# Uneven placement of the next step's max products over the turns of an attention step

**Profiler page.** One profiled execution on the slowest core, in us unless ns is written; L12 is line 12 of the kernel. 1 busy time (PEld: TensorE's weight loads), 2 busy tenths in 40 slices (PEclk: granted clock), 3 DMA queues, 4 the chain that ended last, 5 costly groups with the idle time before them and its releaser, 6 DMA issues.

```text
span 1330.1 us, 25484 instructions
## 1 busy us (share of the span) xinstructions
PE 1229.5 (92%) x8927; PEld 635.5 (48%) x8927; DVE 1039.8 (78%) x2290; ACT 871.5 (66%) x1054; POOL 618.5 (47%) x355
## 2 busy tenths in 40 slices
PE   7859989999999999979999978999999999998987
PEld 4535634444544545535666541344444444445543
DVE  4317889999999994259999858888888888885776
ACT  2316756676677667546777356398898898985513
POOL 2212203223364040008999418277777777776600
PEclk9979989999999999998999985599999999998998
DMA  5688887676565521103666679053443443400000
GB/s 157 222 245 271 260 237 154 160 185 141 141 155 119 97 38 67 40 1 125 194 212 213 181 199 207 1 96 71 94 94 71 96 93 71 97 1 25 1 0 17
DMA packets 102125, 161.26 MB, mean 121 GB/s; under 512 B 9680, under 2 KB 58576, under 8 KB 101504
## 3 DMA queue, kind: packets, MB, share of 16 engines
q1 hardware_dynamic: 100528, 158.40, 46.9%
q10 hardware_dynamic: 1488, 1.42, 0.4%
HBM read 114.60 MB, written 45.18 MB: 120 GB/s over the span
## 4 chain that ended last, share of the span: by engine, by line
PE 72%; DVE 9%; issue 7%; ACT 5%; SPq 3%; DMA 2%; POOL 1%; POOLq 0%; ACTq 0%; DVEq 0%
PE PS L605 17%; PE PS L558 16%; PE PS L589 15%; PE PS L306 6%; PE PS L315 6%; PE PS L1011 2%; ACT Pz L727 2%; DVE Pz L648 1%; PE PS L582 1%; SPq L294 1%; PE PS L437 1%; ACT Pz L725 1%; SPq L495 1%; PE PS L872 1%; DMA Pz<-in_ctxT 1%
## 5 line engine op out<-in xcount | busy, mean ns | idle before, releaser
L727 ACT ACTIVATE Pz<-PS 128x1024 f32<-128x1024 f32 x488 | 475.9, 1021 | 162.2 <-PE PS L589 156.8
L558 PE MATMUL PS<-Kz,Qz 96*128 96x512 bf16 x1024 | 371.1, 403 | 23.7 <-DMA Qz<-q_parts 10.6
L648 DVE CUSTOM_DVE_ANT_0 Pz<-PS,Tz 128x512 bf16<-128x512 f32 x512 | 334.3, 690 | 50.3 <-PE PS L558 48.7
L745 POOL TENSOR_TENSOR Pz<-Pz 128x1024 int32<-128x1024 int32 x128 | 303.4, 2371 | 129.6 <-ACT Pz L727 129.2
L589 PE MATMUL PS<-Qz,Kz 99*128 99x256 bf16 x2048 | 316.0, 275 | 9.9 <-ACT Pz L725 3.0
L645 DVE TENSOR_REDUCE mx<-PS 128x1 f32<-128x512 f32 x448 | 289.6, 687 | 13.9 <-PE PS L558 13.3
L605 PE MATMUL PS<-Pz,Vz 128*17 128x256 f32 x4096 | 272.9, 384 | 2.6 <-POOL Pz L745 2.4
L589 PEld LDWEIGHTS PS<-Qz,Kz 99*128 99x128 bf16 x2048 | 189.8, 98 | 130.1 <-issue 41.9
L558 PEld LDWEIGHTS PS<-Kz,Qz 96*128 96x128 bf16 x1024 | 99.7, 98 | 185.7 <-DVE mx L648 74.3
L605 PEld LDWEIGHTS PS<-Pz,Vz 128*17 128x17 f32 x4096 | 94.4, 97 | 145.1 <-issue 77.4
L384 POOL TENSOR_TENSOR Pz<-Pz 128x512 bf16<-128x512 f32 x64 | 73.3, 1163 | 140.8 <-ACT Pz L346 140.7
(11 more groups left out here) (226 smaller groups left out, 1332.6 us busy)
## 6 DMA issues: line engine op xcount, KB each, us to landing
k_parts<-Pz SPq DMA_DIRECT2D x192, 128.0 KB
Kz<-k_parts SPq DMA_DIRECT2D x64, 384.0 KB, 4.8
v_ones<-Pz SPq DMA_DIRECT2D x32, 544.0 KB, 5.0
Vz<-v_ones SPq DMA_DIRECT2D x64, 272.0 KB, 6.1
Pz<-in_ctxT SPq DMA_DIRECT2D x32, 512.0 KB, 4.0
Kz<-k_parts SPq DMA_DIRECT2D x64, 256.0 KB, 5.6
Kz<-k_parts SPq DMA_DIRECT2D x64, 128.0 KB, 5.9
Pz<-in_mask_pieces SPq DMA_DIRECT2D x16, 512.0 KB, 7.0
```

What stands on the lines that cost most here:

```text
L558: e.matmul(PS[:, unit_bank(L, k, u) if bank is None else bank, :], Qz[0:ROWS, o:o + 128], Kz[b][0:ROWS, hh, c * CH:c * CH + CH], start=Tru ...
L648: e.tensor_tensor_reduce(junk[:, u % 3, :], ps, masks[:, tt, c * CH:c * CH + CH], 1.0, LOWEST, ALU.add, ALU.max, to).then_inc(sem("at_seen ...
L727: m = e.activation(probs(i), PS[:, 2 * (i % 2):2 * (i % 2) + 2, :].rearrange("p a n -> p (a n)"), ACT.Exp)
L745: e.tensor_tensor(to, to, shown[:, i // 2:i // 2 + 1, :].broadcast_to([128, HG, T]), ALU.mult)\
```

**Old kernel.**

| what | value |
|---|---|
| median of 3 runs (lowest to highest) | 1332.96 us (1328.48 to 1334.24) |
| the profiled execution, its own time | 1332.1 us |
| its span in the profile | 1330.1 us |
| granted TensorE clock, mean of the span | 0.951 |
| busy over the span: PE, DVE, ACT, POOL | 92%, 78%, 66%, 47% |
| units of the second layer | 802.0 to 1193.7 us |
| ACT's copy of the rows starts (second layer), three of eight | 948.50, 998.50, 1048.51 us |
| busy from 1005 to 1054 us (49.00 us): PE, DVE, ACT, POOL | 47.60, 42.94, 43.88, 36.83 us |
| first unit of turn 11 and of turn 12 on PE (turn 11: 3.28 us) | 1037.84, 1041.12 us |
| L648, one maximum after another on DVE (starts 1046.69, 1047.31, 1047.92) | 0.62 us apart |
| L685 (the first copy of the row maxima), 16 times | 171 ns least, 507 median, 1182 most |

**Task.**

```python
Q = query @ Wq.T + bq
K = key @ Wk.T + bk
V = value @ Wv.T + bv
Q = Q.reshape(b, -1, NUM_HEADS, HEAD_DIM).transpose(0, 2, 1, 3)
K = K.reshape(b, -1, NUM_HEADS, HEAD_DIM).transpose(0, 2, 1, 3)
V = V.reshape(b, -1, NUM_HEADS, HEAD_DIM).transpose(0, 2, 1, 3)
energy = jnp.einsum('bhqd,bhkd->bhqk', Q, K) / np.sqrt(HEAD_DIM).astype(np.float32)
energy = jnp.where(mask == 0, jnp.float32(-1e+20), energy)
attention = jax.nn.softmax(energy, axis=-1)
x = jnp.einsum('bhqk,bhkd->bhqd', attention, V)
x = x.transpose(0, 2, 1, 3).reshape(b, -1, D_MODEL)
return x @ Wo.T + bo
```

**Change tried.** The second layer's table of units is replaced. The turns had one unit ahead of the even scores, one ahead of the odd scores and two behind, 64 in all. Now turns 0 to 12 have one, two and one, with a second one behind in turns 3, 7 and 11; turn 13 has a single unit, behind the odd scores; turns 14 and 15 stay. The sum is 64 again. By it `LEAD[1]` (units of a step done ahead of its predecessor's start) goes from 12 to 9 and `DONE[1]` (those ahead of the rows) from 4 to 1. The first layer's table stays. In `at_dve_top`, which both layers use, the two copies that round to bf16 become maxima over an axis of length one, with the same values.

```diff
@@ -49,7 +49,7 @@
 UNITS = 2 * HG * (S // CH)
 STEPS = 2 * NG
 UNITS_AT = (((1, 1, 1),) + ((1, 2, 2), (1, 1, 2)) * 6 + ((1, 0, 1), (1, 1, 2), (0, 0, 1)),
-            ((1, 1, 2),) * 16)
+            ((1, 2, 1), (1, 2, 1), (1, 2, 1), (1, 2, 2)) * 3 + ((1, 2, 1), (0, 0, 1), (1, 1, 2), (1, 1, 2)))
 OWN = 13
 ROWS_AT = 14
 
@@ -682,11 +682,11 @@
             e.wait_ge(sem("at_seen"), at_count(L, k, UNITS, UNITS + 3))
             e.tensor_reduce(mneg[:, :], mx[:, :, :], AX.X, ALU.max, negate=True).then_inc(sem("at_top"), 1)
             e.wait_ge(sem("at_top"), at_count(L, k, 4, 1))
-            e.tensor_copy(mparts[:, 0, :], mneg[:, :]).then_inc(sem("at_top"), 1)
+            e.tensor_reduce(mparts[:, 0, :], mneg[:, :].unsqueeze(2), AX.X, ALU.max).then_inc(sem("at_top"), 1)
             e.wait_ge(sem("at_top"), at_count(L, k, 4, 2))
             e.tensor_tensor(mres[:, :], mneg[:, :], mparts[:, 0, :], ALU.subtract).then_inc(sem("at_top"), 1)
             e.wait_ge(sem("at_top"), at_count(L, k, 4, 3))
-            e.tensor_copy(mparts[:, 1, :], mres[:, :]).then_inc(sem("at_top"), 1)
+            e.tensor_reduce(mparts[:, 1, :], mres[:, :].unsqueeze(2), AX.X, ALU.max).then_inc(sem("at_top"), 1)
             e.wait_ge(sem("at_top"), at_count(L, k, 4, 4))
             e.tensor_tensor(mparts[:, 2, :], mres[:, :], mparts[:, 1, :], ALU.subtract)\
                 .then_inc(sem("at_mparts"), 1)
```

**Effect.** The kernel needs nearly the same time, 0.46% less.

| | before | after |
|---|---|---|
| median (lowest to highest) of 10 runs each | 1330.68 us (1324.94 to 1334.24) | 1324.62 us (1322.12 to 1326.76) |
| ratio | 1 | 0.9954, 95% interval 0.9937 to 0.9971 |
| profiled execution: its span | 1330.1 us | 1322.8 us |
| first unit (L648) to the first copy of the rows (L701) | 42.37 us | 40.97 us |
| first to second copy of the rows (the first step) | 54.14 us | 52.09 us |

The account below looks back on a forecast made before the run. In the second layer's attention PE, ACT and DVE were near their limit, tied by buffers, most turns paced by ACT; waits were left to save. 4.2 + 1.3 + 0.5 = 6.0 us, so 1333.0 becomes 1327.0 us, range 1319 to 1334.

Parts of the forecast that it names:

- The rows: Second layer, turn 13: with one unit and a short reduce, ACT's 0.60 us wait goes at seven step boundaries, 4.2 us.
- The copy: DVE's row maxima at turn 13: first copy takes 0.84 us against 0.17 for its neighbours; becomes a short reduce.
- Two units ahead, a fifth in turns 3, 7 and 11: Second layer's turns: next even scores 0.23 us forward, odd scores with a fifth unit 0.22 us later; zero for both.
- Ahead of the first step: Before the second layer's first rows: one unit instead of four removes PE's 1.16 us wait for DVE, about 1.3 us.
- The first layer: First layer's attention, with the same placement: its copies give perhaps 0.5 us.
- The rival: Fifth unit costs a whole DVE pass, 0.62 us, in three turns of eight steps: 14.9 us, giving 1341.9; slower 0.09.
- the prediction's milder case: Turns with a fifth unit: only PE's 0.22 us shows, 5.3 us come back and the time stays at 1332 us.

**Why the time fell by 6.1 us, and where the prediction's reasons were right or wrong.**

The prediction said 1327.0 us from 1333.0, a gain of 6.0 us; the kernel went from 1330.68 to 1324.62 us. That the sum came out is partly luck: it counted one boundary too many, took the copy for a cause that it was not, had 0.5 us for the first layer that is not there, and left out 1.5 us in the first step.

**The main cause is the new table of units: a turn 13 with one unit instead of four, and one unit instead of four ahead of the first rows. It is not the copies.** With the table alone the kernel took 0.9940 (0.9922 to 0.9959) of the time before, with the short reduces alone 0.9987 (0.9976 to 0.9997). In the profiles about 3.3 us of the gain lie at the step boundaries, 1.4 ahead of the first rows and 1.5 in the first step.

**The rows.** The prediction: DVE's slow copy and the units queued at turn 13 make the rows late, ACT stands 0.60 us, and this goes at seven step boundaries, 4.2 us. The wait went from 0.60 us to zero and a step from 50.00 to 49.42 us. But only six boundaries had the wait. At the seventh the interval is 49.42 us in both kernels: no units of a further step stood in that turn 13. The intervals between the first and the last copy of the rows fell by 4.8 us together, and 1.5 of that is the first step's own, told below; so the boundaries gave about 3.3 us.

**The copy.** The prediction took the first copy's 0.84 us for the copy's own cost and a short reduce for the remedy. That step failed. The copy ended at 1045.47 us, and POOL's product, begun at 1043.08 with 2.37 us, at 1045.45. With the short reduces alone the reduce took 0.16 us and the subtraction behind it, with both inputs in SBUF, took 0.64 us and ended at 1041.88, POOL at 1041.85. In the profiles of all six kernels every long one of these operations, eight in each, ends 0.01 to 0.03 us behind the end of the POOL operation beside it. So the copy or the subtraction on 8 elements a row stands until POOL's operation is over, and the swap hands the standing from the one to the other. It still shortens ACT's wait from 0.60 to 0.40 us in the old table; in the new one it is worth nothing: 49.41 us a step with the copies, 49.42 without. The Trainium skill, "SBUF — State Buffer", section "Who interferes with whom", states that VectorE and GpSimd share a pair of SBUF ports as an exclusive lock, that VectorE's copies in a two-port mode contend for it, that its operations with two SBUF inputs contend with a GpSimd instruction that reads SBUF, and that on this chip `tensor_reduce` never does. The traces agree: a copy of 0.84 us and a subtraction of 0.64 to 0.74 us end with POOL's product, and the reduce beside it takes 0.16 us.

**Two units ahead, a fifth in turns 3, 7 and 11.** The prediction counted zero for both together: two units ahead of the odd scores bring the next even scores forward, the fifth unit puts the odd scores of its turn back. Four turns took 12.15 us before and after, so the zero holds, but as the difference of two real effects that lie elsewhere. Two units ahead of the odd scores in turns 0 to 12, with four in every turn, brought four turns to 11.97 us and the step from 49.78 (the old table, also with short reduces) to 49.22 us. The odd scores of the turns with PE's mask came 0.21 us later in that kernel too, which has no fifth unit, so that delay comes from the second unit ahead of them. A turn 13 with one unit needs its three units elsewhere: placed behind the odd scores of turns 3, 7 and 11 they brought four turns to 12.36 us and the step to 50.06 us, and the kernel was only 0.14% faster than before. The table with both has 12.15 us and 49.42 us. In steps, against the short reduces alone (49.78 us): two ahead gives 0.56 us, the lighter turn 13 gives the last 0.40 us of the wait, which would make 49.78 - 0.56 - 0.40 = 48.82 us, and the three fifth units take back 0.6 us, to 49.42. The kernel with two ahead and no fifth unit bears this out: in its last interval, where ACT had no wait for rows, it took 48.85 us. The error was to read ACT as bound by its own work where the named waits ended: behind a turn with PE's mask 1.12 us passed from the mask copy to the next exponential and not its 0.96, because the even scores came late.

**Ahead of the first step.** The prediction: one unit instead of four before the rows takes away PE's wait of 1.16 us for DVE, 1.3 us. Measured from the first unit to the first rows: 42.37 to 40.97 us, 1.40 us; every kernel with one unit there has 40.97 or 40.98, every one with four 42.36 or 42.37. The size was right, and so was the unit that held PE up. But PE does not stop waiting: DVE's row maxima end 40.3 us behind the first unit in both kernels; PE had its row products waiting behind the queued units until 41.7 us, and now starts them at 40.3, after a wait of 1.59 us for those maxima.

**What was missed: the first step.** It fell by 2.05 us, of which 0.58 is any step's; the other 1.47 us were in no term. The number of units is not the reason: 64 lie between the first and the second copy of the rows in both kernels, and eight of them ahead of the step's turns. What differs is the clock. The windows before and after (from:to, length, busy of PE, PEld, DVE, ACT, POOL, granted clock, DMA share, GB/s), and then those of the kernel with the fifth units behind the odd scores:

```profile
848.00:850.00 2.00, 1.91 (x6) 0.49 (x4) 1.03 (x3) 1.57 (x2) 2.00 (x1) 0.50 0.02 4
...
856.00:858.00 2.00, 2.00 (x17) 0.70 (x10) 0.50 (x3) 0.42 (x1) 0.52 (x1) 0.50 0.00 0
```

```profile
848.00:850.00 2.00, 1.15 (x4) 0.29 (x3) 2.00 (x7) 1.32 (x2) 1.08 (x1) 1.00 0.02 8
...
852.00:854.00 2.00, 2.00 (x14) 0.86 (x16) 1.70 (x7) 1.17 (x2) 1.59 (x1) 0.50 0.00 0
```

```profile
848.00:850.00 2.00, 1.78 (x12) 0.96 (x11) 2.00 (x7) 0.68 (x1) 0.00 (x0) 1.00 0.00 0
850.00:852.00 2.00, 1.87 (x21) 0.74 (x21) 2.00 (x8) 1.97 (x3) 1.58 (x1) 1.00 0.00 0
```

Before, PE ran at 1.2 GHz (a granted clock of 0.50) until 858.4 us, 14.0 us of it behind the first copy of the rows. After, it had 2.4 GHz from 847.7, lost it at 851.2 and had it again from 854.6: 7.9 us at the low level behind the first rows. In the kernel with the fifth units behind the odd scores it came back 5.4 us behind the rows and did not fall again. The first step took 4.1 us more than a later one before, 2.7 after and 1.3 in that third kernel, so the excess follows the time at the low level. The clock first came back 45.5 to 46.4 us behind the first unit in the three kernels with one unit in turn 13 and 55.8 to 56.4 in the three with four, so this gain belongs to the table; why it came back earlier, and why it fell again in some, is left open. Ahead of the second fall, from 848 to 850 us, PE was busy 1.15 us of 2 after the change and 1.78 in the third kernel.

**The first layer.** The 0.5 us put down for it are not there. Of its eight copies only one stood (1.18 us, under another operation of POOL), and the next four steps behind its first took 47.30, 47.37, 47.29 and 47.37 us before and 47.29, 47.37, 47.29 and 47.37 after.

**The rival** had the fifth unit cost a whole DVE pass of 0.62 us in three turns of eight steps, 14.9 us in all. It costs about 0.2 us in each of these turns, the 0.22 us that PE needs for it: DVE had room. That was the prediction's milder case, in which 5.3 us come back and nothing is gained. About 0.6 us a step does come back, but two units ahead of the odd scores give nearly as much, 0.56. And only seven steps hold such turns, since the last step has no units.

**The rest of the sum, from the profiles.** 1.40 us ahead of the first step and 4.8 from the first to the last copy of the rows were gained; the first unit starts 0.3 us later after; behind the last rows 132.2 us pass before and 130.8 after, 1.4 less with the same work. That adds to the 7.3 us between the spans. The last part lies in a short stretch of the last attention step, where PE waits 3.0 us for DVE and the clock falls: it is at the low level for 6.8 us before and for 3.4 after, and behind the wait the same eight small products took 1.84 us before and 1.03 after. The kernel with the table alone took 130.9 us behind its last rows, the three other variants 132.7 to 133.4. Nothing in that stretch was changed, and why the clock fell at another moment is left open.

**What to carry to other kernels.**

Where several engines are each near their limit, the order within a turn decides: moving one product of 0.22 us in each of 13 turns from behind the odd scores to ahead of them was worth 0.56 us in a step of 50, and adding one in each of three turns cost 0.6. Read such a place by the time from one instruction's start to the next on the engine that paces the loop, and compare it with the same pair elsewhere; a wait of 0.1 us is not named by the waits but shows there. Before replacing a slow small VectorE operation look whether its end falls on the end of a GpSimd operation: then it is the standing that counts, and a faster instruction hands it on to the next one of a kind that stands, here the subtraction with two inputs in SBUF.

**What the hardware showed that was not expected.**

A DVE operation on 128x8 elements took 0.17 us alone and 0.64 to 0.91 us at the row maxima of a second-layer step, when POOL's 2.37 us product was under way (up to 1.23 us once in the first layer, under another POOL operation); the profile books this standing as the length of the operation and not as idle time before it. And the reduce with one input that rounds the same 8 elements to bf16 took 0.16 us all sixteen times, also under the same product. At the start of the second layer's attention the time at 1.2 GHz behind the first rows (14.0, 7.9 and 5.4 us in three kernels) went with how much longer the first step was than a later one (4.1, 2.7 and 1.3 us).
